# Four heads of a long convolution moved ahead: their outputs copied by ScalarE and multiplied by q on GpSimd

**Profiler page.** One profiled execution on the slowest core, in us unless ns is written; L12 is line 12 of the kernel. 1 busy time (PEld: TensorE's weight loads), 2 busy tenths in 40 slices (PEclk: granted clock), 3 DMA queues, 4 the chain that ended last, 5 costly groups with the idle time before them and its releaser, 6 DMA issues.

```text
span 606.2 us, 8941 instructions
## 1 busy us (share of the span) xinstructions
PE 503.5 (83%) x2630; PEld 314.1 (52%) x2651; DVE 281.1 (46%) x737; ACT 175.5 (29%) x341; POOL 169.8 (28%) x165
## 2 busy tenths in 40 slices
PE   4976599999999997169999998864996879899980
PEld 2452244445444435169888888822444757555540
DVE  2386656656756613821111111048998462222224
ACT  0210054444444464023233333201000312444430
POOL 6000000000000001025566556353680027533330
PEclk9997999999999999559999999985998699999995
DMA  8068909330930006911212222187211103311116
GB/s 266 4 141 148 249 21 228 43 38 5 247 41 2 0 3 217 406 36 60 64 61 69 69 61 61 52 298 313 42 35 35 36 26 105 89 43 43 43 44 216
DMA packets 42688, 60.02 MB, mean 99 GB/s; under 512 B 23660, under 2 KB 37388, under 8 KB 41630
## 3 DMA queue, kind: packets, MB, share of 16 engines
q1 hardware_dynamic: 36326, 45.34, 26.6%
q0 software_dynamic: 5184, 14.16, 8.0%
q10 hardware_dynamic: 1152, 0.20, 0.2%
HBM read 46.10 MB, written 13.39 MB: 98 GB/s over the span
## 4 chain that ended last, share of the span: by engine, by line
PE 65%; DMA 15%; DVE 9%; issue 5%; ACT 2%; POOL 2%; SPq 1%; ACTq 0%; DVEq 0%; POOLq 0%
PE st_ps L1204 9%; DMA parts<-rows,src_row 8%; PE bank L1175 5%; PE bank L1346 5%; PE bank L1306 5%; PE bank L1180 5%; PE st_ps L1331 5%; PE bank L1308 4%; PE st_ps L1329 4%; PE st_ps L1238 3%; PE st_ps L1156 2%; PE bank L1274 2%; PE bank L1259 2%; DMA wall<-msplit 2%; DVE mx L782 2%
## 5 line engine op out<-in xcount | busy, mean ns | idle before, releaser
L782 DVE TENSOR_REDUCE mx<-bank 128x2 f32<-128x512 f32 x128 | 84.5, 689 | 43.2 <-PE bank L1308 40.2
L1204 PE MATMUL st_ps<-wall,parts 128*128 (+1 forms) x340 | 87.7, 389 | 0.7 <-DVE parts L691 0.7
L427 POOL DMA_INDIRECT results<-parts,dst_row x54 | 53.0, 981 | 94.8 <-ACT parts L976 94.8
L670 DVE COPY h_sb<-wall 128x1024 f32 x31 | 21.6, 696 | 101.2 <-PE bank L1175 100.1
L1204 PEld LDWEIGHTS st_ps<-wall,parts 128*128 128x128 f32 (+1 forms) x340 | 58.7, 190 | 14.1 <-issue 8.6
L1175 PEld LDWEIGHTS bank<-parts,h_sb 128*128 128x128 f32 x496 | 63.0, 201 | 3.6 <-ACT parts L957 1.8
L1175 PE MATMUL bank<-parts,h_sb 128*128 128x128 f32 x496 | 64.1, 285 | 1.0 <-ACT parts L957 1.0
L1308 PE MATMUL bank<-wall 96*128 96x256 bf16 x256 | 50.7, 280 | 7.5 <-DMA wall<-q_parts_by_row 7.2
L1306 PE MATMUL bank<-masks,identb 128*128 128x512 bf16 x121 | 47.8, 395 | 5.4 <-DVE mx L782 5.1
L421 POOL DMA_INDIRECT parts<-rows,src_row x31 | 42.6, 1374 | 32.1 <-DVE src_row L655 18.5
L463 POOL COPY v_buf<-v_all 128x128 f32 (+1 forms) x8 | 2.3, 293 | 172.1 <-PE bank L1346 144.7
(11 more groups left out here) (175 smaller groups left out, 736.9 us busy)
## 6 DMA issues: line engine op xcount, KB each, us to landing
wall<-in_w_moe SPq DMA_DIRECT2D x4, 3072.0 KB, 12.1
wall<-in_w_moe SPq DMA_DIRECT2D x1, 4864.0 KB, 16.7
wall<-in_w_moe SPq DMA_DIRECT2D x1, 4096.0 KB, 15.4
parts<-results SPq DMA_DIRECT2D x16, 256.0 KB, 4.5
rows<-h_sb SPq DMA_DIRECT2D x8, 256.0 KB, 3.9
wall<-kernels_with_d SPq DMA_DIRECT2D x16, 128.0 KB, 3.2
q_parts_by_row<-parts SPq DMA_DIRECT2D x4, 384.0 KB, 4.0
wall<-k_parts_by_row SPq DMA_DIRECT2D x8, 192.0 KB
```

The costliest lines, as they stand in the source:

```text
L427: pool.indirect_dma_start(yd[:, :], bass.IndirectOffsetOnAxis(dst_row[:, t:t + 1], 0), y_sb[p], None).then_inc(m["stored"][p], 16)
L782: dve.tensor_reduce(mx[:, p, 2 * u:2 * u + 2], bk(u % 2).rearrange("p (h k) -> p h k", h=2), AX.X, ALU.max).then_inc(S["s_reduced"], 1)
L1204: ins = pe.matmul(bk(6 + p)[:, 0:D], hidden[p][0:r, P * c:P * (c + 1)], weights[0:r, bass.ds(e, 1), w0:w0 + D].rearrange("p o n -> p (o n) ...
```

**Old kernel.**

- measured time: 607.51 us
- profiled execution, its own time: 607.97 us
- its span: 606.2 us
- busy: PE / DVE / ACT / POOL: 503.5 / 281.1 / 175.5 / 169.8 us
- products, POOL L483: 32 of 1050 ns
- copies of turned rows, ACT L910: 32 of 384 ns
- expert weights of layer 1, time to landing: 16.7 us
- chain that ended last: PE 65%, DMA 15%, DVE 9%, issue 5%

**Computes.**

```python
kv = jnp.einsum('bhil,bhjl->bijhl', k_, v_)
kv_f = jnp.fft.rfft(kv, n=fft_size)
kernel_f = jnp.fft.rfft(ssm_kernel, n=fft_size)
y = jnp.fft.irfft(kv_f * kernel_f, n=fft_size)[..., :L]
out = y + kv * D[None, None, None, :, None]
out = jnp.einsum('bijhl,bhil->bjhl', out, q_)
...
x = x + _L0_ffn_ref(_layernorm(x, axis=-1), L0_ffn_router_w, L0_ffn_W1, L0_ffn_W2)
x = x + _L1_xattn_ref(ctx_2048, ctx_2048, _layernorm(x, axis=-1), L1_xattn_ssm_kernel, L1_xattn_D, 8)
x = x + _L1_ffn_ref(_layernorm(x, axis=-1), ...)
```

**Patch.** The heads are taken in the order 12 to 15, 0 to 11. The first four go to PSUM early and ScalarE copies them to SBUF. Once q is there, GpSimd multiplies them by q and VectorE only sums them, one of them after every second head of its own. The products have six buffers, in space that holds the first layer's weights before. TensorE convolves six heads ahead of the turn of the rows, where it did three. The loops are written out.

```diff
+KVB = 6
+EARLY = 4
+HEADS = [HC - EARLY + i for i in range(EARLY)] + list(range(HC - EARLY))
+PAIR = [0, 1, 2, 0] + [j % 4 for j in range(HC - EARLY)]
...
-                if not first:
-                    sp.wait_ge(S["conv_done"], 2 * h - 6)
...
+            def toep_load(n):
+
+                if n >= TB:
+                    sp.wait_ge(S["conv_done"], 2 * (n - TB + 1))
+                src = bass.AP(tensor=kc.tensor, offset=HEADS[n] * (P - 1 + LC), ap=[[1, P], [1, LC]])
+                sp.dma_start(toep[n % TB], src).then_inc(toep_in[n % TB], 16)
+
+            for n in range(TB):
+                toep_load(n)
             results_in(sp, 0)
             sp.dma_start(moe_w[1], a["w_moe1"]).then_inc(S["lay1_in"], 16)
             sp.dma_start(sgu, a["sgu"]).then_inc(S["lay1_in"], 16)
             sp.dma_start(sdn, a["sdn"]).then_inc(S["lay1_in"], 16)
...
+            for n in range(TB, HC):
+                toep_load(n)
...
+            def pool_weigh(n):
+
+                h = HEADS[n]
+                for c in range(2):
+                    pool.wait_ge(S["y_moved"], 2 * n + c + 1)
+                    if n > 0:
+                        pool.wait_ge(S["y_summed"], 2 * n)
+                    q = hT[:, c, :].rearrange("p (b n) -> p b n", b=B)[:, :, CW * h:CW * h + CW]
+                    pool.tensor_tensor(y_prod[c].rearrange("p (b j i) -> p b i j", b=B, j=CW),
+                                       y_conv[n][c].rearrange("p (b i j) -> p b i j", b=B, i=CW),
+                                       q.unsqueeze(3).to_broadcast([P, B, CW, CW]), ALU.mult
+                                       ).then_inc(S["y_weighed"], 1)
...
-            products(0, 0, True)
-            products(1, 1, True)
-            products(2, 0)
+            for n in range(6):
+                products(n)
             pow_rstd(pool, 2)
...
+            for n in range(6, 10):
+                products(n)
+            pool.wait_ge(S["tr_copied"], 3 * B)
+            for n in range(EARLY):
+                pool_weigh(n)
+                if n + 10 < HC:
+                    products(n + 10)
+            for n in range(EARLY + 10, HC):
+                products(n)
             pow_rstd(pool, 3)
...
+            def sum_early(n):
+
+                h = HEADS[n]
+                for c in range(2):
+                    dve.wait_ge(S["y_weighed"], 2 * n + c + 1)
+                    dve.tensor_reduce(convT[:, c, :, CW * h:CW * h + CW],
+                                      y_prod[c].rearrange("p (b j i) -> p b j i", b=B, j=CW), AX.X, ALU.add
+                                      ).then_inc(S["y_summed"], 1)
...
+            for n in range(EARLY, HC):
+                weigh(n)
+                if n % 2 == 1 and n - EARLY < 2 * EARLY:
+                    sum_early((n - EARLY) // 2)
...
             moe_scalar(act, 0)
+            for n in range(EARLY):
+                for c in range(2):
+                    act.wait_ge(S["conv_done"], 2 * n + c + 1)
+                    act.activation(y_conv[n][c], bk(2 * PAIR[n] + c), ACT.Copy).then_inc(S["y_moved"], 1)
             copy_rows(act, 2)
...
+            def convolve(n):
+
+                p, j = n % KVB, n - EARLY
+                pe.wait_ge(toep_in[n % TB], 16 * (n // TB + 1))
+                pe.wait_ge(S["kv_done"], 2 * n + 2)
+                if n == 3:
+                    pe.wait_ge(S["y_moved"], 2)
+                if n == EARLY:
+                    pe.wait_ge(S["y_moved"], 2 * EARLY)
+                if j >= 4:
+                    pe.wait_ge(S["conv_used"], 2 * (j - 3))
+                k = PAIR[n]
...
             pe.wait_ge(M[0]["y_done"], MOE[0]["tiles"])
-            for h in range(3):
-                convolve(h, 0, h, first=True)
+            for n in range(EARLY + 2):
+                convolve(n)
             turn_rows(pe, 2)
             pe.wait_ge(S["tr_copied"], 3 * B)
-            convolve(3, 0, 3, first=True)
...
+            for n in range(EARLY + 2, HC):
+                convolve(n)
```

More of the change, by code:

```diff
@@ L223, in build @@
         x_tiles = wall[:, at1 + 2176: at1 + 2176 + D * MOE[1]["tiles"]].rearrange("p (t d) -> p t d", d=D)
+        kv += [x_tiles[:, 4 * i:4 * i + 4, :].rearrange("p t d -> p (t d)").rearrange("p (c n) -> p c n", c=2)
+               for i in range(KVB - 2)]
+        at_d = at1 + 2176 + D * MOE[1]["tiles"]
+        y_conv = [[wall[:, at_d + 512 * (2 * i + c): at_d + 512 * (2 * i + c + 1)] for c in range(2)]
+                  for i in range(EARLY)]
+        y_prod = [wall[:, at1 + 512 * c: at1 + 512 * (c + 1)] for c in range(2)]
         at_c = 6 * 2048
@@ L234, in build @@
                  "oT_done oT_copied wo_done x_added const_rows dve_chain pool_chain act_chain "
-                 "lay1_in ctxl_in kv_done conv_done conv_used kpad_in kpad_done kpad_out convT_done back_done back_added "
+                 "lay1_in ctxl_in kv_done conv_done conv_used y_moved y_weighed y_summed kpad_in kpad_done kpad_out convT_done back_done back_added "
                  "out_done sh_up sh_sil sh_act sh_tr sh_trc sh_dn sh_dn_used").split()
@@ L371, in _ @@
             sp.wait_ge(M[0]["w2_done"], MOE[0]["tiles"])
-            def toep_load(h, p, first=False):
-                if not first:
-                    sp.wait_ge(S["conv_done"], 2 * h - 6)
[L377 to L381, removed]
+            def toep_load(n):
[5 more added lines that the diff above has]
+                toep_load(n)
             results_in(sp, 0)
@@ L385, in _ @@
             sp.dma_start(sdn, a["sdn"]).then_inc(S["lay1_in"], 16)
-            with sp.Fori(1, HC // TB) as i:
-                for k in range(TB):
-                    toep_load(TB * i + k, k)
+            for n in range(TB, HC):
+                toep_load(n)
             rows_out(sp, 3)
@@ L475, in _, with products @@
             pool.wait_ge(M[0]["w2_done"], MOE[0]["tiles"])
[L477 to L480, removed]
+            def products(n):
+                if n >= KVB:
+                    pool.wait_ge(S["conv_done"], 2 * (n - KVB + 1))
+                h = HEADS[n]
                 for c in range(2):
-                    k = ctx_l[:, c, :, cols]
-                    pool.tensor_tensor(kv[p][:, c, :].rearrange("p (b i j) -> p b i j", b=B, i=CW),
+                    k = ctx_l[:, c, :, CW * h:CW * h + CW]
+                    pool.tensor_tensor(kv[n % KVB][:, c, :].rearrange("p (b i j) -> p b i j", b=B, i=CW),
                                        k.unsqueeze(3).to_broadcast([P, B, CW, CW]),
@@ L486, in products @@
                                        ALU.mult).then_inc(S["kv_done"], 1)
-            products(0, 0, True)
-            products(1, 1, True)
-            products(2, 0)
-            pow_rstd(pool, 2)
[L492 to L495, removed]
+            def pool_weigh(n):
[11 more added lines that the diff above has]
+                products(n)
+            pow_rstd(pool, 2)
+            for n in range(6, 10):
[7 more added lines that the diff above has]
+                products(n)
             pow_rstd(pool, 3)
@@ L867, in _, with weigh @@
             add_and_norm(norm, lambda lo, hi: combine(dve, 0, lo, hi))
-            def weigh(h, k):
-                cols = slice(CW * h, CW * h + CW) if isinstance(h, int) else bass.ds(h * CW, CW)
+            def weigh(n):
+                h, turn = HEADS[n], n - EARLY
                 pv = [prod[c].rearrange("p (b j i) -> p b j i", b=B, j=CW) for c in range(2)]
                 for c in range(2):
[L874 to L878, removed]
+                    dve.wait_ge(S["conv_done"], 2 * n + c + 1)
+                    if turn > 0:
+                        dve.wait_ge(S["convT_done"], 2 * turn - 1 + c)
+                    q = hT[:, c, :].rearrange("p (b n) -> p b n", b=B)[:, :, CW * h:CW * h + CW]
+                    y = bk(2 * PAIR[n] + c).rearrange("p (b i j) -> p b j i", b=B, i=CW)
                     dve.tensor_tensor(pv[c], y, q.unsqueeze(2).to_broadcast([P, B, CW, CW]), ALU.mult
@@ L881, in weigh @@
                 for c in range(2):
-                    dve.wait_ge(S["conv_used"], 2 * h + c + 1)
-                    dve.tensor_reduce(convT[:, c, :, cols], pv[c], AX.X, ALU.add).then_inc(S["convT_done"], 1)
-            dve.wait_ge(S["tr_copied"], 3 * B)
[L886 to L890, removed]
+                    dve.wait_ge(S["conv_used"], 2 * turn + c + 1)
+                    dve.tensor_reduce(convT[:, c, :, CW * h:CW * h + CW], pv[c], AX.X, ALU.add
+                                      ).then_inc(S["convT_done"], 1)
+            def sum_early(n):
+                h = HEADS[n]
+                for c in range(2):
[3 more added lines that the diff above has]
+                                      ).then_inc(S["y_summed"], 1)
+            dve.wait_ge(S["tr_copied"], 3 * B)
+            for n in range(EARLY, HC):
+                weigh(n)
+                if n % 2 == 1 and n - EARLY < 2 * EARLY:
+                    sum_early((n - EARLY) // 2)
             def add_conv(lo, hi):
```

(16 more changed lines are left out.)

**Forecast.** TensorE's wait for the reload until 421.7 was to bound it: transposes from 428.7, about 5 us, then VectorE's 33.7 us from 433.7 to 467.4, 7.5 us later than before. Forecast 615 us, between 611 and 619.

**Outcome.** Run time went up by 1.2%.

The changed kernel takes 616.01 us (median of 4 runs, 613.68 to 618.51) against 608.99 us (607.33 to 610.65) of the kernel before beside it: a ratio of 1.0116, with a 95% interval of 1.0062 to 1.017. It is slower by about 7 us. The profiled execution took 615.72 us, with a span of 613.9 us.

What follows compares the result with a forecast made beforehand.

Steps and rivals of the forecast that it cites:

- The main cause: TensorE before the transposes: stands at head number five until 421.7, while the normed rows lie ready from about 417 to 421.
- The time: Whole kernel: 615 us, between 611 and 619, with a chance of 0.89 of slower.
- the landing: Loads' queue: the first Toeplitz reload, behind 4.9 MB of expert weights, takes up to 17.6 us, landing at about 421.7.
- The fifth and sixth head behind it: TensorE before the transposes: 4.4 us for one head started from idle, 2.6 us for the next.
- The transposes and copies: After head number six: begin at about 428.7 and take about 5 us with eight ScalarE copies of 0.38 us.
- VectorE's multiplications and sums: VectorE after q: twelve heads 28.6 us plus four pairs of sums 5.1 us, so 33.7 us in place of 38.2.
- everything ahead of and behind the convolution: Rest of the kernel: taken to be unchanged.
- the norm was taken to be as early as before: Norm before the transposes: normed rows ready from about 417 to 421 us.
- slack for its products: GpSimd during the convolution: has slack for its products and multiplications, 1.04 us each.
- a kernel whose reloads are not late: First reload lands before the weights: VectorE still starts at 421.7, kernel takes 603 us; chance 0.06 of faster by over 0.5%.

**Why the prediction was right, and which of its steps were not.**

**The main cause, right.** The changed kernel is slower because the fifth head, which the change puts ahead of the turn of the rows (the transposes that make q), needs a matrix that lands late. The prediction said that TensorE, whose order is fixed, would stand at the fifth head until the first reloaded Toeplitz matrix had come through behind 4.9 MB of expert weights, and that the turn of the rows would stand behind it. The changed kernel's chain shows that wait: issued at 400.69, landed at 418.6, with TensorE idle for 10.93 us. With those two loads put ahead of the weights, and nothing else altered, the kernel took 609.09 us against 609.63 us of the kernel before; the changed kernel had taken 616.01 us against 608.99 us. With the two heads behind the turn again it took 611.25 us. VectorE's first multiplication by q came 38.4 us after the first product of keys and values, against 26.8 in the kernel before; with the two loads put ahead it came at 30.3. So 8.1 of the 11.6 us belong to the late matrix, and the other 3.5 to the late norm told below.

**The time, right: 615 us forecast, 616.01 us measured.** That is 7.5 us forecast above the 607.51 us known then, and 7.0 us measured above the 608.99 us of the kernel before beside it. Its terms: the landing was forecast as 17.6 us and took 17.9. The fifth and sixth head behind it were to take 7.0 us and took 8.0 (418.67 to 426.70): nearly all of the fifth ran at the lower clock level (1.2 GHz). The granted clock was 0.50 between 419 and 424 us, after the idle 10.93 us. The transposes and copies were to take 5 us and took 3.9 (426.70 to 430.57), at a granted clock of 1.00 between 424 and 430 us. VectorE's multiplications and sums were to take 33.7 us and took 33.4, without waiting for GpSimd's multiplications. It is luck that the two errors of one microsecond cancel. The forecast also took everything ahead of and behind the convolution to be unchanged. In the profiles the first product came 2.7 us earlier and the part behind took 3.6 us longer, and that these nearly cancel is luck too.

**The step that failed: the norm was taken to be as early as before.** The prediction let the normed rows come at 417 to 421 us, as in the kernel before, gave GpSimd slack for its products, and worked out 603 us, a gain of 4.5 us, for a kernel whose reloads are not late. That kernel was run, and took 609.09 us, 0.5 us under the kernel before beside it. What the prediction missed is that GpSimd now makes six products in a row, twelve halves, while VectorE adds the results, where it had paused after the second before. In the kernel before, the longest of VectorE's additions took 1.26 us; it was the second one, and the first took 0.48. In the changed kernel the first one took 5.9 us. These are the two longest, in the timelines of the changed kernel and of the kernel before:

```profile
398.56 5.90 DVE L750 SCALAR_TENSOR_TENSOR x_sb<-parts,pw,x_sb 128x256 f32<-128x256 f32 x1 [19.03 <-DMA parts<-results]
```
```profile
401.78 1.26 DVE L723 SCALAR_TENSOR_TENSOR x_sb<-parts,pw,x_sb 128x256 f32<-128x256 f32 x1
```

The long one ended at 404.46, when GpSimd's twelve halves had just ended at 404.18. The first normed rows then came 15.8 us after the issue of the results' load, 3.5 us later than before. In the changed kernel this lay hidden behind the wait for the matrix, so the forecast time did not suffer; with that wait gone it took 3.3 to 3.5 of the 4.8 us that VectorE's shorter part brings. With seven eighths of three of those products left out as well, the kernel took 605.43 us.

The page "SBUF — State Buffer" of the Trainium skill (section "Who interferes with whom") says that a VectorE instruction with two inputs in SBUF contends with a GpSimd instruction that reads SBUF. The trace agrees: the addition, whose two inputs lie in SBUF, took 5.9 us beside GpSimd's products and 0.48 us without them. The same page of the Trainium skill (section "SBUF: two separate sides") has whichever instruction starts first hold the shared ports to its own end, with the other blocked fully. Here the hold lasted longer than one instruction, over about six half products of 1.0 us each, and the measurement decides.

**What stays open.** The part behind the convolution, from VectorE's last sum to the end, took 3.6 us longer in the profiled execution of the changed kernel (149.9 us against 146.3). It took longer in the one profile of each other kernel with the change as well: 148.9 us with the two heads behind the turn, 151.1 with the two loads ahead of the weights, 149.7 with three of GpSimd's early products formed for one batch row of eight in addition. In these four TensorE had stood 3.2 us when the last sum came, and the granted clock of the 4 us after that sum was 0.50 to 0.62; in the kernel before it had stood 2.5 us, and the clock was 1.00. Whether the change costs time there, and whether the longer stand brings the lower clock, wasn't tried. The medians do not ask for it: the stage from the first product to the last sum is 6.8 us longer and the kernel 7.0 us.

**What to carry to other kernels.**

An engine that runs a fixed order passes on the wait of whatever is put in front: TensorE's 10.93 us at one head held up all that stood behind it. Before independent work is pulled ahead of a critical step, look up when each of its inputs lands, those too that nobody waited for so far. A small load queued behind megabytes landed 17.9 us after its issue here, and two such loads issued ahead of them 4.5 to 5.0 us after; moving these two loads of 128 KB was worth the whole 7 us. And work pulled ahead on GpSimd is not free when VectorE is on the path beside it, as the norm that came 3.5 us later shows: compare one VectorE instruction's time with and without it.

**What the runs showed of the hardware that was not expected.**

A VectorE addition of 128x256 with both inputs in SBUF takes 0.48 us alone. In the kernel before, one that began at 401.78 beside two of GpSimd's half products took 1.26 us: it ended at 403.04, 0.28 us after the first of the two, while the second ran on until 403.94. In the changed kernel one took 5.9 us and ended 0.28 us after the last of twelve (404.46 against 404.18). The same 0.28 us stand in the run with the two heads behind the turn (403.89 against 403.61) and in the one with the two loads ahead of the weights (404.98 against 404.70).

A row of GpSimd instructions without a pause does not explain this by itself. The two in the kernel before followed each other without a pause as well. And four normed rows written beside such a row of eight half products in the changed kernel took 4.26 us, about one row per half product, against 1.38 us for four without. What lets VectorE in between two of GpSimd's instructions wasn't tried.
